# The null expert's term: GpSimd accumulation in a scratch sum, or rescaled x1 rows stored to the output

## The edit

x1 goes to a scratch of its own. With xn2 = (x1 - mean) * rstd, the sum x1 + gate * xn2 is written as x1 * (1 + gate * rstd) - gate * rstd * mean: ScalarE makes it from reloaded x1 tiles, one activation and one plain store to the output for each of ten tiles, between its first four weight splits and its first turned chunk. Eight of the reloaded tiles lie where expert 1's second weights come later. GpSimd starts to add experts' results, now into the output, once all these stores have landed. The null work on GpSimd and the copy at the end are gone. As the output has no spare rows, each expert's empty slots are pointed at a row that is not otherwise in its last chunk (short operations on VectorE and 9 small matmuls); y there is scaled by a zero gate.

```diff
-                    sp.dma_start(x1_t[T, :, :], x1[:, (T - 1) % 2, :]).then_inc(g_x1s[T % 2], 16)
-                    sp.wait_ge(g_x1s[0], 16 * (T // 2 + 1))
+                    sp.wait_ge(g_x1s[0], 16 * (T // 2))
...
+            with ExitStack() as early:
+                base = sb(early, "base", [P, T - 2, D], F32)
+            w2_1 = [sb(ph, f"w2_{n}1", [P, FK, D], F32R) for n in ("hi", "lo")]
+            w2_0 = [sb(ph, f"w2_{n}0", [P, FK, D], F32R) for n in ("hi", "lo")]
+            w2_hi, w2_lo = [w2_0[0], w2_1[0]], [w2_0[1], w2_1[1]]
...
-                    load_null(0, 0)
...
-                        pool.indirect_dma_start(sum_dram, bass.IndirectOffsetOnAxis(row_col[:, 0:1], 0), y_sb[:, :], None,
-                                                bounds_check=NP + P - 1, compute_op=ALU.add).then_inc(z_ys, 16)
+                        pool.indirect_dma_start(out, bass.IndirectOffsetOnAxis(row_col[:, 0:1], 0), y_sb[:, :], None,
+                                                bounds_check=N - 1, compute_op=ALU.add).then_inc(z_ys, 16)
...
-                    def begin_null(t, b, more):
-
-                        if not (isinstance(t, int) and t == 0):
-                            pool.wait_ge(z_na, t * 16)
-                        pool.wait_ge(z_nl, t * 16 + 16)
-                        pool.sem_inc(pool_passed, 1)
-                        if more:
-                            load_null(t + 1, 1 - b)
-
-                    def scale_null(t, b):
-                        nc.gpsimd.tensor_copy(null_gate[:, b:b + 1], gates[:, 2, ds(t, 1)]).then_inc(z_ng, 1)
-                        pool.wait_ge(z_ng, t + 1)
-                        pool.sem_inc(pool_passed, 1)
-                        nc.gpsimd.tensor_scalar(null[:, b, :], null[:, b, :], null_gate[:, b:b + 1], None, ALU.mult).then_inc(z_nm, 1)
-
-                    def add_null(t, b, rows=P):
-                        pool.wait_ge(z_nm, t + 1)
-                        pool.sem_inc(pool_passed, 1)
-                        pool.dma_start(sum_t[ds(t, 1), 0:rows, :].rearrange("t p n -> (t p) n"), null[0:rows, b, :],
-                                       accum_op=ALU.add).then_inc(z_na, 16)
-
-                    def step(g, t, b, more=True, rows=P):
-
-                        begin_null(t, b, more)
-                        add_y(g)
-                        scale_null(t, b)
-                        added_y(g)
-                        add_null(t, b, rows)
...
-                    next_gather(3)
-                    step(0, 0, 0)
-                    next_gather(4)
-                    step(1, 1, 1)
-                    with pool.Fori(1, T // 2 - 1) as j:
-                        for b in range(2):
-                            g = j * 2 + b
-                            next_gather(g + 3)
-                            step(g, g, b)
-                    with pool.If(lead > T - 2):
-                        next_gather(T + 1)
-                    step(T - 2, T - 2, 0)
-                    with pool.If(lead > T - 1):
-                        next_gather(T + 2)
-                    step(T - 1, T - 1, 1, False, LAST)
-                    pool.wait_ge(z_na, 16 * T)
-
-                    with pool.If(lead > T):
-                        with pool.Fori(T, lead) as g:
-                            next_gather(g + 3)
-                            add_y(g)
-                            added_y(g)
-                    with pool.If(lead > T - 1):
-                        add_y(lead)
-                        added_y(lead)
-                    with pool.If(lead > T - 2):
-                        add_y(lead + 1)
-                        added_y(lead + 1)
+                    pool.wait_ge(z_rows, 1)
+                    pool.wait_ge(z_bst, 16 * T)
+                    with pool.Fori(0, lead) as g:
+                        next_gather(g + 3)
+                        add_y(g)
+                        added_y(g)
...
+                            if first and q == 4:
+                                for t in range(T):
+                                    sp.dma_start(base_of(t), x1_t[t, :, :]).then_inc(z_bl[t], 16)
...
-                    total = sp.value_load(chunk0[0:1, NX:NX + 1], min_val=NX, max_val=NCH)
-                    sp.wait_ge(z_added, total + 2)
-                    sp.dma_start(out, sum_dram[0:N, :]).then_inc(z_fin, 16)
-                    sp.wait_ge(z_fin, 16)
...
+                            act.wait_ge(z_bst, 16 * T)
...
+                    def keep_base(t):
+
+                        act.wait_ge(z_bl[t], 16)
+                        nc.scalar.activation(base_of(t), base_of(t), ACT.Identity, scale=null[:, 0, t:t + 1], bias=null[:, 1, t:t + 1]).then_inc(z_base, 1)
+                        act.wait_ge(z_base, t + 1)
+                        rest = min(P, N - t * P)
+                        act.dma_start(out[t * P:t * P + rest, :], base_of(t)[0:rest, :]).then_inc(z_bst, 16)
+
                     for q in range(4):
                         split_hi(0, 0, q)
+                    act.wait_ge(z_null, 1)
+                    for t in range(T):
+                        keep_base(t)
...
+                    step(nc.vector.tensor_tensor(null[:, 0, :], gates[:, 2, :], stats2[:, :, 1], ALU.mult))
+                    step(nc.vector.tensor_tensor(null[:, 1, :], null[:, 0, :], stats2[:, :, 0], ALU.mult))
+                    nc.vector.tensor_scalar(null[:, 1, :], null[:, 1, :], -1.0, None, ALU.mult)
+                    nc.vector.tensor_scalar(null[:, 0, :], null[:, 0, :], 1.0, None, ALU.add).then_inc(z_null, 1)
+                    ends = pre3[:, 2, 1:NX + 1]
+                    nc.vector.tensor_tensor(lane[:, 0, :], pickAB[:, 0, 0, 0:NX], pickAB[:, 1, 0, 0:NX], ALU.add)
+                    step(nc.vector.tensor_scalar(lane[:, 1, :], ends, float(P), -float(P), ALU.mult, ALU.add))
+                    step(nc.vector.tensor_tensor(lane[:, 2, :], b[:, :, 0], lane[:, 1, :], ALU.is_ge))
+                    step(nc.vector.tensor_tensor(lane[:, 2, :], lane[:, 2, :], lane[:, 0, :], ALU.mult))
+                    nc.vector.tensor_scalar(lane[:, 3, :], lane[:, 2, :], -1.0, 1.0, ALU.mult, ALU.add).then_inc(z_free, 1)
+                    step(nc.vector.scalar_tensor_tensor(lane[:, 4, :], pre3[:, 1, 0:NX], -float(P), lane[:, 4, :], ALU.mult, ALU.add))
+                    step(nc.vector.tensor_scalar(lane[:, 4, :], lane[:, 4, :], float(P), None, ALU.add))
+                    step(nc.vector.scalar_tensor_tensor(lane[:, 4, :], lane[:, 2, :], float(4 * P), lane[:, 4, :], ALU.mult, ALU.add))
...
-                    step(nc.vector.tensor_scalar(row_f[:, :], in_slot, 0.0, spare[:, :], ALU.is_equal, ALU.mult))
-                    nc.vector.scalar_tensor_tensor(row[:, :], in_slot, -float(P), row_f[:, :], ALU.add, ALU.add)
                     nc.vector.tensor_scalar(tok[:, 0:NCH], in_slot, -float(P), 0.0, ALU.add, ALU.max).then_inc(z_tok, 1)
+
+
+                    wide = [P, NX, NCH]
+                    step(nc.vector.tensor_scalar(lane[:, 1, :], ends, -1.0, None, ALU.add))
+                    step(nc.vector.tensor_tensor(spare_tok[:, :, :], iota_row[:, 0:NCH].unsqueeze(1).broadcast_to(wide),
+                                                 lane[:, 1, :].unsqueeze(2).broadcast_to(wide), ALU.is_equal))
+                    dve.wait_ge(z_before, 1)
+                    step(nc.vector.tensor_tensor(lane[:, 5, :], ps_sp[:, 0, 0:NX], lane[:, 4, :], ALU.add))
+                    step(nc.vector.tensor_scalar(spare_tok[:, :, :], spare_tok[:, :, :], tok_id[:, 0:1], None, ALU.mult))
+                    for e in range(NX):
+                        nc.vector.tensor_scalar(spare_hot[:, e, :], iota_row[:, :], lane[:, 5, e:e + 1], None, ALU.is_equal).then_inc(z_lane, 1)
...
+                    dve.wait_ge(z_spare, 1)
+                    step(nc.vector.tensor_copy(row_f[:, :], ps_sp[:, 1, 0:NCH]))
+                    step(nc.vector.scalar_tensor_tensor(row_f[:, :], in_slot, 0.0, row_f[:, :], ALU.is_equal, ALU.mult))
+                    nc.vector.scalar_tensor_tensor(row[:, :], in_slot, -float(P), row_f[:, :], ALU.add, ALU.add).then_inc(z_rows, 1)
...
+                    pe.wait_ge(z_free, 1)
+                    nc.tensor.matmul(ps_sp[:, 0, 0:NX], lower[:, :], lane[:, 3, :], start=True, stop=True).then_inc(z_before, 1)
...
+                        pe.wait_ge(z_lane, e + 1)
+                        m = nc.tensor.matmul(ps_sp[:, 1, 0:NCH], spare_hot[:, e, :], spare_tok[:, e, :], start=(e == 0), stop=(e == NX - 1))
+                    m.then_inc(z_spare, 1)
```

More of the change, by code:

```diff
@@ L66, in build_program @@
     winv_dram = dram("winv_scratch", [TR * P, 1], F32)
-    sum_dram = dram("sum_scratch", [NP + P, D], F32)
+    x1_dram = dram("x1_scratch", [NP, D], F32)
     xn2_dram = dram("xn2_scratch", [NP, D], F32)
@@ L875, in _ @@
                     u_t = u_dram.rearrange("(t p) n -> t p n", p=P)
-                    x1_t = sum_dram.rearrange("(t p) n -> t p n", p=P)
+                    x1_t = x1_dram.rearrange("(t p) n -> t p n", p=P)
```

(60 more changed lines are left out.)

## The computation

```python
# x: (1250, 1024) f32, 20000 edges of 8 types
x = x + gnn(layernorm(x), edges)          # x1: relational GNN with a gate
xn = layernorm(x)                          # of x1
logits = xn @ router_w + router_b          # 8 experts and a null expert
probs = softmax(logits)
gates = top-2 of probs, zero elsewhere     # not renormalised
y_e = gelu(xn @ w1[e]) @ w2[e]             # 1024 -> 512 -> 1024, e = 0..7
out = x + sum_e gates[e] * y_e + gates[null] * xn
```

## Baseline

| what | value |
| --- | --- |
| median of 3 runs | 1983.34 us (1982.37 to 1985.83) |
| the profiled execution | 1982.67 us, its span 1981.0 us |
| PE busy over the span | 1792.5 us (90%) |
| POOL busy over the span | 799.7 us (40%) |
| mean granted TensorE clock | 0.942 |

### One profiled run, no edit

One profiled execution on the slowest core, in us unless ns is written; L12 is line 12 of the kernel. 1 busy time (PEld: TensorE's weight loads), 2 busy tenths in 40 slices (PEclk: granted clock), 3 DMA queues, 4 the chain that ended last, 5 costly groups with the idle time before them and its releaser, 6 DMA issues. The chain is left out here.

```text
span 1981.0 us, 26631 instructions
## 1 busy us (share of the span) xinstructions
PE 1792.5 (90%) x8000; PEld 1463.7 (74%) x8001; DVE 800.6 (40%) x1210; ACT 597.6 (30%) x692; POOL 799.7 (40%) x890
## 2 busy tenths in 40 slices
PE   6999999999999898998989989996899849887994
PEld 5888888888888676876868868884677648665883
DVE  8853410001003444434444444543656565244440
ACT  2310111111113333333423424332433224243330
POOL 0017777767775655554323323431000003543221
PEclk9999999999999999998989989998798859898997
DMA  5232333332225655555565656666554138798655
GB/s 199 103 111 74 87 93 92 92 111 87 69 72 189 200 181 183 181 195 182 167 202 201 205 201 223 204 214 228 198 178 170 72 136 251 181 250 209 191 127 146
DMA packets 126911, 319.77 MB, mean 161 GB/s; under 512 B 23006, under 2 KB 23381, under 8 KB 126733
## 3 DMA queue, kind: packets, MB, share of 16 engines
q1 hardware_dynamic: 78444, 183.45, 26.3%
q0 software_dynamic: 46928, 132.47, 24.4%
q10 hardware_dynamic: 1440, 2.62, 0.4%
HBM read 226.92 MB, written 96.49 MB: 163 GB/s over the span
## 5 line engine op out<-in xcount | busy, mean ns | idle before, releaser
L748 PE MATMUL ps_y<-w_hi,xT_lo 128*128 128x512 f32 x1600 | 630.9, 394 | 8.1 <-DVE w_lo L556 2.5
L749 PE MATMUL ps_y<-w_lo,xT_hi 128*128 128x512 f32 x1600 | 625.9, 391 | 0.0
L750 PE MATMUL ps_y<-w_hi,xT_hi 128*128 128x512 f32 x1600 | 625.9, 391 | 0.0
L696 DVE SCALAR_TENSOR_TENSOR msg<-msg,winv,part_hi 128x1024 f32 x176 | 225.7, 1282 | 431.5 <-ACT part_hi L514 431.4
L496 ACT ACTIVATE y_out<-ps_y 128x512 f32<-128x512 f32 x200 | 119.3, 597 | 815.8 <-PE ps_y L750 721.0
L748 PEld LDWEIGHTS ps_y<-w_hi,xT_lo 128*128 128x128 f32 x1600 | 302.4, 189 | 78.7 <-issue 11.1
L750 PEld LDWEIGHTS ps_y<-w_hi,xT_hi 128*128 128x128 f32 x1600 | 301.9, 189 | 64.0
L749 PEld LDWEIGHTS ps_y<-w_lo,xT_hi 128*128 128x128 f32 x1600 | 302.3, 189 | 62.4
L419 POOL DMA_INDIRECT msg<-y_scratch,row_idx x176 | 190.3, 1081 | 384.6 <-PE ps_u L793 330.6
L514 ACT ACTIVATE part_hi<-msg,winv 128x1024 fp32r x176 | 193.8, 1145 | 133.6 <-PE ps_u L793 75.9
L352 POOL DMA_INDIRECT slot_scratch<-rec_buf,scat_idx x160 | 203.9, 1274 | 62.9 <-issue 44.8
(11 more groups left out here) (243 smaller groups left out, 2072.5 us busy)
## 6 DMA issues: line engine op xcount, KB each, us to landing
y_scratch<-y_out SPq DMA_DIRECT2D x190, 256.0 KB, 2.1
w_stage<-w_all SPq DMA_DIRECT2D x80, 512.0 KB, 5.5
e_stage<-w SPq DMA_DIRECT2D x64, 512.0 KB, 5.2
u_scratch<-u_sb SPq DMA_DIRECT2D x20, 512.0 KB, 3.0
sum_scratch<-x SPq DMA_DIRECT2D x11, 512.0 KB, 3.0
u_sb<-u_scratch SPq DMA_DIRECT2D x10, 512.0 KB, 3.6
u_rows<-u_scratch SPq DMA_DIRECT2D x10, 512.0 KB, 5.0
y_root<-y_scratch SPq DMA_DIRECT2D x10, 512.0 KB, 5.8
```

Source lines behind the costliest of these rows:

```text
L696: nc.vector.scalar_tensor_tensor(m, m.bitcast(F32), winv[:, ds(g, 1)], part_hi[:, j, :].bitcast(F32), ALU.mult, ALU.subtract)
L748: nc.tensor.matmul(ps_y[:, (half * T + t) % 4, :], lo, w_hi[half][:, k, :], start=(k == 0), stop=False)
L749: nc.tensor.matmul(ps_y[:, (half * T + t) % 4, :], hi, w_lo[half][:, k, :], start=False, stop=False)
L750: i = nc.tensor.matmul(ps_y[:, (half * T + t) % 4, :], hi, w_hi[half][:, k, :], start=False, stop=(k == KT - 1))
```

## Timing with the edit

The kernel now needs 2.9% less time.

| | before | after |
| --- | --- | --- |
| median of 4 runs | 1983.14 us (1982.37 to 1985.83) | 1926.35 us (1922.20 to 1932.51) |
| ratio | 1 | 0.9714, 95% interval 0.9686 to 0.9742 |
| the profiled execution, its span | 1982.67, 1981.0 us | 1932.51, 1930.8 us |

The kernel is 2.9% faster, 57 us by the medians. The profiled executions differ by only 50 us: the one of after is the slowest of its four.

What follows compares the result with a forecast made beforehand. The prediction took GpSimd's order of transfers, not TensorE, to bound the last phase's first ten chunks. From 1983 us, minus 38 for chunks, minus 18 for the copy, plus 11 for the start gave 1938, stated as 1939 us, range 1929 to 1953.

Steps and rivals of the forecast that it cites:

- the pace of the chunks: Last phase, first ten chunks: without the null add each takes 12.3 instead of 16.1 us, giving back 38 us.
- the copy: End of the last phase: the copy to the output, issued at 1963.26 with the span ending at 1981.0, saves 18 us.
- the start: Start of the last phase: x1 loads and stores, ScalarE's ten activations and issues, and VectorE's operations cost 11 us in all.
- Main cause: Last phase, first ten chunks: GpSimd's chain of expert's add, null add, next expert's add bounds the kernel, not TensorE.
- the gather: Start of the last phase: first weights and the gather queue behind 10 MB of added x1 loads and stores; within 11 us.
- The strongest way to slower: Last phase: DMA engines can't keep up, chunks stay at 16.1 us, start costs 25 us: 1990 us; chance of slower 0.03.

Runs made afterwards that it cites:

- second pair: One more trace each of the kernels before and after, both unchanged; the last phase takes 387.6 us before and 336.3 us after.
- second comparison: The kernel after, unchanged, run again beside the kernel before: 1922.68 us (5 runs) against 1978.92 us, ratio 0.9724 (0.9698 to 0.9750).

## Afterwards

### Why the prediction had the direction and the main cause, but too small a gain

The forecast was 1939 us, between 1929 and 1953; measured were 1926.35 us, 3 us below the range. The sum was -38 for the pace of the chunks, -18 for the copy, +11 for the start, -45 us in all. Two pairs of traces of the kernels before and after give -50.0 and -51.3 us, the medians -56.8 and -56.2.

- **Main cause: the null work on GpSimd.** Before, the expert adds from the second to the eleventh each waited for a null add, and each null add for an expert's, so that a chunk took 15 to 18 us instead of 12.3. With all null work taken out and the copy kept, the kernel took 1939.76 us against 1978.29, and from first to last add 254.6 us instead of 297.2; the kernel after takes 254.3. That the null work held the first ten intervals above TensorE's own pace was right.
- **Its size, the step that failed.** I took one pair of adds (16.1 us apart) for all and got 10 x 3.8 = 38 us. The ten intervals between adds of before are 15.3, 17.2, 16.1, 15.1, 15.2, 17.2, 17.9, 16.8, 16.0 and 17.6 us, 16.4 on average. The kernel after takes 11.0 for the first of them and 12.2 to 12.4 for the others. From first to last add it is 42.9 us (44.0 in the second pair). The term was 5 us short: 3.5 us because the pair that I read was on the quick side, the rest mostly by the first interval.
- **Chain or load?** I argued from waits alone. With the null tiles still loaded, scaled and added, but added elsewhere and no longer waited for by the expert's add, the kernel took 1951.76 us against 1978.29: 26.5 us of the 42.9 from first to last add. The other 16 us went only with the null work itself. In that run the DMA engines were 0.94 busy against 0.72 without null work, adds took up to 9.9 us to land, GpSimd worked 62 us in 100 against 27, and it still waited for a null add ahead of some gathers. Which of these costs the 16 us stays open. So the waits are worth 26.5 us or more, and that they are worth all of it is not shown.
- **The copy, too large.** From its issue to the end it spans 17.7 us, and I took all of it. Before, the end comes 24.5 us after the last add starts; after, 10.7 us, though that add lands in 6.5. In the 4.2 us left then the trace shows no engine at work, and it does not tell what they are. The copy is worth 13.8 us, and with it put back into the kernel after the same stretch grew by 14.3.
- **The start, too dear.** I took 11 us for the traffic, ScalarE's ten rows and VectorE's operations together. ScalarE did need 17 us for ten activations of 1.24 us and ten issues, 1616.2 to 1633.3 us, but the first chunk was turned only at 1633.9 to 1635.9, so that ScalarE did not hold it up. What cost most was traffic, as I had said of the gather: the first one landed in 8.9 us instead of 4.4, beside base loads and stores. Without the base rows it landed in 5.0, and the first add came 5.3 us earlier in the phase. With the table of spare rows the start costs 6.7 us.
- **What the sum cannot hold.** The three corrections, -5 and +4 and -4, turn -45 into -50 us, and that is 1933 us, inside the range. The other 5 to 7 us of the medians are in no pair of traces. The beginning of the last phase moved between 1584.5 and 1593.7 us over all kernels, before and after alike, and the profiled run of after was the slowest of its four. The ratio of the second comparison, 0.9698 to 0.9750 of 1978.92 us, is a gain of 49 to 60 us. Two more kernels have the code of after ahead of the last phase: the one with the copy put back was 35.2 us faster than before by the medians, and its last phase was 36.4 us shorter; the one without base rows 56.1 and 56.7 us. Neither gained anything ahead of the phase. That speaks for drift and against a real gain there, but does not prove it. My range allowed for no such drift, and that the time fell below it is in part luck of the runs.
- **The strongest way to slower** was that the DMA engines could not serve weights, gathers and adds at the faster pace, which would have given 1990 us. They could: 189 to 227 GB/s at 0.70 to 0.79 busy after 1656 us, and every chunk from the fourth at 12.3 to 12.4 us.

That adds into the same rows must wait for one another is also what the Trainium skill says, in "DMA: Bandwidth & Descriptors", section "Rules for kernel authors": an accumulate reads its destination and writes it later, and what lands in between is lost. By that rule the waits of before could not be dropped while both adds reached the same rows; no run here tried it, as the kernel whose expert adds did not wait sent its null adds elsewhere.

The same section of the Trainium skill says that the indices of one accumulating scatter must be unique. That fits the change's table of spare rows, which picks for each empty slot a row not otherwise in its chunk; no run here leaves it out. By the first add of the run without base rows the table costs 1.4 us against before, and 2.2 us against the kernel without null work.

### What to carry to other kernels

Where two accumulating adds go to one tensor, ask whether one of them can be a plain store made earlier: it leaves the chain and takes its load and GpSimd work with it (42.9 us here, of which taking off the expert add's wait alone gave 26.5), and the final copy may go too. Size such a term from all its repeats (first to last add), not from one pair, and size a removed end from the last common event to the end of the span in both shapes. Where the traces' difference is smaller than the medians', compare where the common phases begin before looking for a cause in the change.

### What the runs showed of the hardware that was not expected

- After the last expert add had landed (6.5 us after its start) the span went on for 4.2 us more, and the same in the second trace (6.2 us, then 4.2); where a copy followed, the end came 0.3 us after the copy had landed (1963.26 + 17.4 = 1980.7 of 1981.0 us).
- The first gather of 128 rows landed in 4.4 us with the DMA engines 0.59 busy (1623 to 1628 us of before), and in 8.9 to 9.7 us beside 10 MB of plain loads and stores (three runs), with all of them busy (from 1624 to 1636 us of after).
- Gaps and a lower clock went together: with TensorE idle 10 us in 60 its granted clock was 0.92 to 0.94 over 164 us, without gaps 1.00. What this clock costs no run here tells.
- The phases ahead of the one changed moved by up to 9 us between runs of nearly the same code, while the changed phase repeated within 1.0 us.
